# Late modulation chunks on VectorE, and other call sequences, in an eight-core state-space block

### Which function is being tuned?

```python
mod = (silu(c) @ wmod).reshape(4, 6, 1, -1)          # c 4x512, wmod 512x3072
sa, ca, ga, sb, cb, gb = (mod[:, i] for i in range(6))
ga = (2 * (ga >= 0) - 1) * maximum(abs(ga), 0.25)    # gb likewise
h = layernorm(x) * (1 + ca) + sa
x = x + ga * state_space(h)   # projection to 18560 columns, causal conv of 4 taps, silu,
                              # 128 heads in 8 groups with decaying states, gate, RMS norm, out projection
h = layernorm(x) * (1 + cb) + sb
x = x + gb * ffn(h)           # base product, plus 8 low-rank experts, the top 2 of each token
```

### What was edited?

TensorE keeps chunks 0 and 1. For chunks 2 to 5 the host lays the weights out the other way round, `silu(c)` is also loaded as a row that all partitions hold (into unused room of `state`), and VectorE multiplies a 128x512 piece of weights by it and sums along the columns, one call for each of 16 columns of `mod_sb`. The bank is no longer used for them; `mod_shift` adds the 1 to chunk 4. All waits on the sums follow. Beside this, the calls in the prologue, step and closing lists of TensorE, ScalarE, VectorE and GpSimd stand in another sequence; SyncE's list keeps its sequence. GpSimd's `x_times_D` has one wait more.

```diff
             def load_wmod(m):
-                wait_pos(sp, mod_ps, m - 1)
+                if m >= 4:
+                    sp.wait_ge(modcol_done, KT * (m - 3))
+                elif m >= 2:
+                    sp.wait_ge(mod_ps, m - 1)
...
+            def silu_of_row():
+                act.wait_ge(cr_ld, 16)
+                A(silu_row, silu_row, ACT.Silu).then_inc(row_done, 1)
...
-            def late_columns():
-                dve.wait_ge(mod_ps, 6)
-                for m in (2, 3, 5):
-                    V.tensor_copy(mchunk(m), obank[:, m * KT:(m + 1) * KT]).then_inc(modcol_done, 1)
-                V.tensor_scalar(mchunk(4), obank[:, 4 * KT:5 * KT], 1.0, None, ALU.add).then_inc(mod_ready, 1)
+            def mod_column(m, k):
+                dve.wait_ge(row_done, 1)
+                dve.wait_ge(wmod_ld[m % 2][2 * k // KT], 16 * (m // 2 + 1))
+                n = (m - 2) * KT + k
+                wait_pos(dve, modcol_done, n - 1)
+                V.tensor_tensor_reduce(yin[:, n % 2, :], wmod_sb[m % 2][:, k, :], silu_row, 1.0, 0.0, ALU.mult, ALU.add, mod_sb[:, m * KT + k:m * KT + k + 1]).then_inc(modcol_done, 1)
+
+            def mod_shift():
+                dve.wait_ge(modcol_done, 3 * KT)
+                V.tensor_scalar(mchunk(4), mchunk(4), 1.0, None, ALU.add).then_inc(mod_ready, 1)
```

The lists of TensorE for a step of even number, cut to its first part:

```diff
                 if m == 0:
+                    g_transposes(T - 1, 0)
                     project(s)
-                    inter(T, 0)
-                    intra(T, 0)
-                    g_transposes(T - 1, 0)
-                    x_transposes(s + 1 - LAG)
                     x_transposes(s - LAG)
                     gate(T, 0)
+                    scores(T + 1)
+                    intra(T, 0)
+                    inter(T, 0)
+                    g_transposes(T - 1, 1)
+                    project(s + 1)
...
```

GpSimd's prologue list, where it changes:

```diff
-                split(PRO_PIECES[7])
+                prefix_x(0, 0)
                 x_dt(0, 0)
                 x_rest(0, 0)
-                prefix_x(0, 0)
+                split(PRO_PIECES[7])
                 split(PRO_PIECES[8])
                 s_rest(0, 0)
```

More of the change, by code:

```diff
@@ L231, in build @@
         ln_bank = (proj[0], proj[1], xbank, gbank)
-        c_ld, wdt_ld, small_ld, conv_ld, nw_ld, d_ld = (sem(n) for n in ("c_ld", "wdt_ld", "small_ld", "conv_ld", "nw_ld", "d_ld"))
+        c_ld, cr_ld, wdt_ld, small_ld, conv_ld, nw_ld, d_ld = (sem(n) for n in ("c_ld", "cr_ld", "wdt_ld", "small_ld", "conv_ld", "nw_ld", "d_ld"))
         x_ld = [sem(f"x_ld{t}") for t in range(PT + MT)]
@@ L789, in lead @@
                 project(10)
+                project(11)
                 x_transposes(8)
                 x_transposes(9)
+                first_state()
                 scores(0)
[L793 to L796, removed]
             def close():
+                gate(14, 0)
+                gate(14, 1)
                 g_transposes(13, 0)
+                scores(15)
                 inter(14, 0)
-                gate(14, 0)
-                scores(15)
-                gate(14, 1)
-                gate(15, 0)
[L805 to L810, removed]
+                prefix_state(7, 1)
+                out_half(13, 0)
+                inter(14, 1)
+                g_transposes(13, 1)
+                intra(14, 0)
+                tile_state(7, 0)
+                tile_state(7, 1)
+                gate(15, 0)
+                inter(15, 0)
                 intra(14, 1)
@@ L1011, in step @@
                     heads_of(3)
+                    relus(T + 1, 1)
                     gT_head(T - 1, 1)
+                    tap0(s + 2)
+                    silu_bc(s + 3)
+                    x_evac(s + 1 - LAG)
+                    x_head(T, 1)
+                    heads_of(4)
+                    x_head(T + 1, 0)
+                    heads_of(5)
+                    x_evac(s + 2 - LAG)
                     decays(T + 1, 0)
-                    tap0(s + 2)
-                    relus(T + 1, 1)
+                    silu_bc(s + 2)
@@ L1016, in step @@
+                    tap0(s + 3)
+                    silu_bc(s)
                     decays(T + 1, 1)
-                    heads_of(4)
-                    x_evac(s + 2 - LAG)
+                    silu_bc(s + 1)
+                    heads_of(6)
                     s_head(T + 1, 0)
-                    tap0(s + 3)
                     x_evac(s + 3 - LAG)
+                    silu_bc(s + 4)
+                    tap0(s + 4)
                     gate_silu(T, 1)
-                    x_head(T + 1, 0)
@@ L1051, in step @@
+                    tap0(s + 2)
+                    silu_bc(s + 1)
+                    relus(T + 1, 1)
                     x_evac(s + 2 - LAG)
+                    silu_bc(s)
+                    tap0(s + 3)
+                    silu_bc(s + 2)
                     decays(T + 1, 0)
-                    tap0(s + 2)
+                    heads_of(6)
+                    decays(T + 1, 1)
+                    tap0(s + 4)
                     heads_of(4)
-                    relus(T + 1, 1)
+                    silu_bc(s + 3)
@@ L1186, in lead @@
                 split_hi(PRO_PIECES[5])
+                tap0(6)
+                x_evac(4)
                 split_hi(PRO_PIECES[6])
-                x_evac(4)
-                tap0(6)
-                split_hi(PRO_PIECES[7])
-                x_evac(5)
                 tap0(7)
                 tap0(8)
+                x_evac(5)
+                first_relus(0)
                 x_evac(6)
-                first_relus(0)
+                split_hi(PRO_PIECES[7])
+                split_hi(PRO_PIECES[8])
+                split_hi(PRO_PIECES[9])
                 x_evac(7)
@@ L1414, in step @@
                     tap(s, 1)
-                    y_inter(T, 0)
+                    gT_rest(T - 1, 0)
+                    scores_out(T + 1)
+                    tap(s, 2)
+                    tap(s, 3)
                     weigh(T, 1)
                     rest_of(0)
-                    gT_rest(T - 1, 0)
-                    tap(s, 2)
+                    tap(s + 1, 1)
+                    rest_of(1)
+                    y_inter(T, 0)
+                    rest_of(2)
+                    tap(s + 1, 2)
+                    tap(s + 2, 1)
                     prefix_state(g, 1)
-                    tap(s, 3)
+                    tap(s + 2, 2)
+                    y_all(T, 0)
+                    tap(s + 1, 3)
                     y_inter(T, 1)
-                    gT_rest(T - 1, 1)
-                    tap(s + 1, 1)
-                    scores_out(T + 1)
-                    tap(s + 1, 2)
-                    rest_of(1)
-                    tap(s + 1, 3)
-                    y_all(T, 0)
-                    tap(s + 2, 1)
-                    tap(s + 2, 2)
                     tap(s + 2, 3)
                     weigh(T + 1, 0)
-                    rest_of(2)
+                    gT_rest(T - 1, 1)
                     rest_of(3)
+                    tile_state(g, 0)
                     rest_of(4)
-                    tile_state(g, 0)
-                    y_all(T, 1)
                     tap(s + 3, 1)
@@ L1441, in step @@
                     tap(s + 4, 1)
+                    tile_state(g, 1)
+                    y_all(T, 1)
+                    rest_of(5)
                     tap(s + 3, 3)
[L1443 removed]
                     tap(s + 4, 2)
[L1445 removed]
+                    tap(s + 4, 3)
                     rest_of(6)
                     accumulate(T - 1)
[L1448 removed]
                 else:
+                    gT_rest(T - 1, 0)
+                    tap(s, 1)
                     y_inter(T, 0)
+                    scores_out(T + 1)
+                    tap(s, 2)
                     weigh(T, 1)
[L1452 to L1455 removed]
                     tap(s, 3)
[L1457 removed]
                     rest_of(0)
[L1459 to L1460 removed]
                     y_inter(T, 1)
                     tap(s + 1, 1)
+                    rest_of(1)
                     tap(s + 1, 2)
                     tap(s + 1, 3)
[L1465 to L1467 removed]
                     tap(s + 2, 1)
                     tap(s + 2, 2)
+                    y_all(T, 0)
                     tap(s + 2, 3)
+                    gT_rest(T - 1, 1)
+                    tap(s + 3, 1)
+                    tap(s + 3, 2)
+                    tap(s + 3, 3)
+                    rest_of(2)
                     rest_of(3)
                     prefix_state(g + 1, 0)
+                    tap(s + 4, 1)
+                    weigh(T + 1, 0)
                     rest_of(4)
[L1474 to L1475 removed]
                     y_all(T, 1)
[L1477 removed]
                     tap(s + 4, 2)
[L1479 removed]
+                    accumulate(T - 1)
                     tap(s + 4, 3)
+                    rest_of(6)
                     rest_of(5)
[L1482 removed]
             def constants():
@@ L1648, in lead @@
                 tap(1, 2)
+                dt_one()
                 tap(0, 3)
+                tap(1, 3)
+                dt_error()
```

(158 more changed lines are left out.)

280 lines of the change are left out of this document (110 added, 170 removed).

### What did one profiled run look like?

The page is one execution under the profiler, slowest core; times in us unless marked ns, Lnnn a source line. Parts: engine busy times, 40 slices in busy tenths (PEclk is TensorE's granted clock), DMA queues, the critical chain, the costliest instruction groups (busy, mean ns, idle before and its releaser), DMA issues.

```text
span 645.2 us, 9843 instructions; the slowest of 8 cores (641.1 to 645.2 us)
## 1 busy us (share of the span) xinstructions
PE 583.4 (90%) x3372; PEld 323.8 (50%) x3372; DVE 518.1 (80%) x657; ACT 482.5 (75%) x856; POOL 434.2 (67%) x338
## 2 busy tenths in 40 slices
PE   2899879998999899999998999899989999787677
PEld 2666476454545454545454545454545555343333
DVE  4375456899979998999799979997999799635564
ACT  2377566998899878896988698969896989575321
POOL 1036983487588758765977596849684969497643
PEclk9788957999999899999999999999999999798788
DMA  8857321553425342544344433443345253940000
GB/s 225 262 169 235 105 62 67 184 175 132 136 96 193 131 132 99 187 140 132 99 158 140 148 111 119 175 134 97 131 155 171 100 165 106 190 79 0 1 1 33
DMA packets 24960, 83.46 MB, mean 129 GB/s; under 512 B 3408, under 2 KB 4048, under 8 KB 24784
## 3 DMA queue, kind: packets, MB, share of 16 engines
q1 hardware_dynamic: 24064, 82.25, 41.0%
q10 hardware_dynamic: 848, 0.60, 0.4%
HBM read 82.18 MB, written 0.66 MB: 128 GB/s over the span
## 4 chain that ended last, share of the span: by engine, by line
DVE 41%; PE 28%; POOL 15%; issue 11%; DMA 2%; ACT 1%; SPq 0%; DVEq 0%; POOLq 0%; ACTq 0%
DVE z L1271 11%; DVE wo_lo L370 10%; PE bank L703 5%; DVE dec L1323 4%; PE bank L516 4%; PE bank L517 4%; PE bank L518 4%; DVE wg_lo L370 3%; DVE wx_lo L370 3%; POOL g_sb L1814 2%; DVE g_sb L1315 2%; POOL xdt L1785 2%; POOL s_lo L1835 2%; PE bank L582 2%; POOL xall L1806 2%
## 5 line engine op out<-in xcount | busy, mean ns | idle before, releaser
L1271 DVE SCALAR_TENSOR_TENSOR z<-bank,conv_c,z 128x509 f32<-128x509 f32 (+3 forms) x240 | 169.5, 716 | 24.4 <-ACT z L885 21.2
L516 PE MATMUL bank<-hT_hi,wx_hi 128*128 128x512 f16 (+1 forms) x320 | 120.2, 376 | 0.0
L517 PE MATMUL bank<-hT_lo,wx_hi 128*128 128x512 f16 (+1 forms) x320 | 120.1, 375 | 0.0
L518 PE MATMUL bank<-hT_hi,wx_lo 128*128 128x512 f16 (+1 forms) x320 | 119.9, 375 | 0.0
L1835 POOL TENSOR_TENSOR s_lo<-dec,s_hi 128x1024 f16<-128x1024 f32 x32 | 72.8, 2276 | 32.1 <-ACT s_hi L975 32.1
L1842 POOL TENSOR_TENSOR g_sb<-g_sb,sg 128x512 f32<-128x512 f32 x32 | 40.9, 1277 | 67.4 <-DVE g_sb L1315 61.6
L370 DVE SCALAR_TENSOR_TENSOR wo_lo<-raw,nw,wo_hi 128x512 f16<-128x512 f32 x64 | 81.9, 1329 | 0.0
L885 ACT ACTIVATE z<-bank,conv_c 128x512 f32<-128x512 f32 x80 | 60.1, 751 | 28.5 <-PE bank L518 28.5
L958 ACT ACTIVATE dec<-dec,cols 128x128 f32<-128x128 f32 x256 | 77.9, 390 | 0.0
L582 PE MATMUL bank<-wo_hi,gT_hi 128*128 128x512 f16 x128 | 51.5, 402 | 20.5 <-DVE wo_lo L370 19.5
L923 ACT ACTIVATE xall<-bank 128x512 f32<-128x512 f32 x64 | 37.9, 593 | 30.1 <-PE bank L546 28.9
(11 more groups left out here) (179 smaller groups left out, 1415.4 us busy)
## 6 DMA issues: line engine op xcount, KB each, us to landing
raw<-in_w SPq DMA_DIRECT2D x104, 512.0 KB, 4.1
dec<-cum_dram SPq DMA_DIRECT2D x32, 512.0 KB, 4.8
wo_hi<-in_wmod SPq DMA_DIRECT2D x6, 512.0 KB, 6.4
wo_lo<-in_wmod SPq DMA_DIRECT2D x6, 512.0 KB, 8.5
xall<-in_x SPq DMA_DIRECT2D x4, 256.0 KB, 5.9
wg_hi<-in_wb SPq DMA_DIRECT2D x1, 1024.0 KB, 10.5
z<-gate_dram SPq DMA_DIRECT2D x2, 256.0 KB, 9.2
dec<-in_x SPq DMA_DIRECT2D x2, 256.0 KB, 9.6
```

The source lines that it names most:

```text
L516: mm(out_ap, ah, bh, start=(k == 0), stop=False)
L517: mm(out_ap, ah, bl, start=False, stop=False)
L518: last = mm(out_ap, al, bh, start=False, stop=(k == n_k - 1))
L1271: V.scalar_tensor_tensor(z[:, n % 3, s:w], proj[pos % NPB][:, 0:w - s], conv_w(g, j, 3 - s), z[:, n % 3, s:w], op0=ALU.mult, op1=ALU.add). ...
```

### How long did it take before?

| what | value |
|---|---|
| time, median of three runs | 651.22 us (649.65 to 681.47) |
| the profiled execution, its own time | 647.34 us |
| its span on the slowest core | 645.2 us |
| busy: TensorE / VectorE / ScalarE / GpSimd | 583.4 / 518.1 / 482.5 / 434.2 us |
| busy share of the span | 90% / 80% / 75% / 67% |
| chain that ended last | VectorE 41%, TensorE 28%, GpSimd 15%, issue 11% |

### Faster or slower?

The edit saved 6.4% of the run time.

The changed kernel takes 0.936 of the time of the kernel before (95% interval 0.930 to 0.942). That is 608.3 and 609.2 us against about 650 us, so some 41 us are gone. In some executions of any kernel the cores of a die run at a lower granted clock and take longer, and those are left out of every ratio.

A forecast was written before the change was run, and what follows sets the result against it. It took TensorE's modulation sums, with VectorE waiting behind the last pair, to bound the prologue, and nearly full TensorE and VectorE the steps. 13.45 us plus about 2 us, with nothing elsewhere, gave 651.2 - 15 = 636 us, between 623 and 646.

The forecast's parts named there:

- TensorE's 2.7 us of idle time in a pair of steps: Steps: the most another sequence of the same work could win in a pair; it could lose as much; counted as nothing.
- The term put at nothing: Steps: no gain counted for the new sequence, with TensorE busy 63.32 and VectorE 61.52 of 66 us.
- The closing part was counted as nothing: Closing part: no gain counted for the change, with TensorE busy 91.03 of 117 us.
- The 13.45 us of the last two modulation chunks: Prologue: TensorE's sums of these chunks, between the scores and the twelfth projection, taken off the kernel's time in full.
- The step that failed: Prologue: most of VectorE's 16 added products should fit into its idle time, as it is busy 9.65 of 20 us.
- the estimated 12: Prologue: us for VectorE's 16 products over 512 columns, at the 747 ns of a tap over 511 columns.
- the 15 us forecast: Prologue: whole gain, 13.45 us for the last two chunks and about 2 us of the other 7.52 us.
- the move, on which the forecast rested: Prologue: sums of chunks 2 to 5 go from TensorE to VectorE, taking 20.97 us from TensorE, 15 us less in all.

### Why was the prediction wrong?

The prediction was 636 us, a gain of 15 us, between 623 and 646; the gain was about 41 us. The direction was right, the places were not: the gain came mostly from three stretches in which the prediction counted nothing for the new sequence.

**The steps were counted as nothing; they are the largest part.** The prediction said that another sequence of the same work could win at most TensorE's 2.7 us of idle time in a pair of steps, and put zero. The bound was right, and it was reached: a pair went from 66.1 to 63.3 us, with TensorE idle for none of it, and the steps from the first to the fourteenth from 425.7 to 411.0 us. The term put at nothing is worth 14.7 us. With the new step lists alone, prologue, modulation and closing lists as before, the kernel took 0.971 of its time (631.2 us), 2.9 of the 6.4%.

**The main cause is that the new step lists took away TensorE's idle time, which VectorE's load had made.** Before, VectorE was busy 61.6 of the 66.1 us of a pair, and TensorE's waits there (3.1 us in four steps for the lo half of the output weights, the longest 1.9 us) were the sign of it. Moving the output product behind that wait, in TensorE's list alone, gave 0.4%: VectorE held TensorE up at other matmuls instead. Making those splits over 128 of 512 columns in groups 1 to 6, with every call in its old place, took VectorE to 56.5 us a pair and gave 2.3%, with no idle time left on TensorE. So in the old lists the load is the cause. The changed kernel has VectorE at 55.2 us a pair for the same instructions. The time is gone from instructions that fall beside GpSimd's work less than before, splits of weights above all. Groups of VectorE in two pairs of steps, before (270.9 to 401.4 us) and after (256.5 to 383.2 us):

```profile
L1271 DVE SCALAR_TENSOR_TENSOR z<-bank,conv_c,z 128x509 f32<-128x509 f32 (+5 forms) x60 | 42.3, 715 | 2.0 <-ACT z L885 1.3
L370 DVE SCALAR_TENSOR_TENSOR wo_lo<-raw,nw,wo_hi 128x512 f16<-128x512 f32 x16 | 21.0, 1361 | 0.0
...
L370 DVE SCALAR_TENSOR_TENSOR wg_lo<-raw,wg_hi 128x1024 f16<-128x1024 f32 x8 | 14.4, 1805 | 0.0
```

```profile
L1274 DVE SCALAR_TENSOR_TENSOR z<-bank,conv_c,z 128x511 f32<-128x511 f32 (+5 forms) x60 | 42.7, 717 | 8.6 <-ACT z L882 8.1
...
L371 DVE SCALAR_TENSOR_TENSOR wo_lo<-raw,nw,wo_hi 128x512 f16<-128x512 f32 x16 | 13.4, 891 | 0.0
L371 DVE SCALAR_TENSOR_TENSOR wg_lo<-raw,wg_hi 128x1024 f16<-128x1024 f32 x8 | 10.5, 1314 | 0.0
```

A split (`wo_lo`, `wg_lo`) is the lo half of a weight piece, a tap (`z<-bank`) one pass of the convolution. Two pairs of splits before (the timeline, VectorE's rows, then GpSimd's; start us, us):

```profile
417.71 1.61 DVE L370 SCALAR_TENSOR_TENSOR wo_lo<-raw,nw,wo_hi 128x512 f16<-128x512 f32 x2
423.20 3.42 DVE L370 SCALAR_TENSOR_TENSOR wo_lo<-raw,nw,wo_hi 128x512 f16<-128x512 f32 x2
```

```profile
416.94 1.16 POOL L1796 TENSOR_TENSOR xdt_lo<-xdt,xdt_hi 128x512 f16<-128x512 f32 x1
421.14 1.28 POOL L1842 TENSOR_TENSOR g_sb<-g_sb,sg 128x512 f32<-128x512 f32 x1 [3.03 <-DVE g_sb L1315]
422.37 2.12 POOL L1835 TENSOR_TENSOR s_lo<-dec,s_hi 128x1024 f16<-128x1024 f32 x1
424.45 1.61 POOL L1796 TENSOR_TENSOR xdt_lo<-xdt,xdt_hi 128x512 f16<-128x512 f32 x1
```

The pair of splits at 417.71 us, with GpSimd idle from 418.1 us, takes 1.61 us; the pair at 423.20 us, with GpSimd at work until 426.1 us, takes 3.42 us. After the change (the same rows), four splits stand in a hole of GpSimd's list from 403 to 409 us, and taps, which read the bank, stand beside GpSimd's work:

```profile
394.01 2.96 DVE L1274 SCALAR_TENSOR_TENSOR z<-bank,conv_c,z 128x510 f32<-128x510 f32 x4
402.89 2.73 DVE L371 SCALAR_TENSOR_TENSOR wo_lo<-raw,nw,wo_hi 128x512 f16<-128x512 f32 x4
```

```profile
393.71 2.36 POOL L1861 TENSOR_TENSOR s_lo<-dec,s_hi 128x1024 f16<-128x1024 f32 x1 [0.84 <-ACT s_hi L972]
401.68 1.27 POOL L1868 TENSOR_TENSOR g_sb<-g_sb,sg 128x512 f32<-128x512 f32 x1
409.28 2.14 POOL L1861 TENSOR_TENSOR s_lo<-dec,s_hi 128x1024 f16<-128x1024 f32 x1 [6.33 <-ACT s_hi L972]
```

Over two pairs the mean of these splits fell from 1361 to 891 ns, while the taps stayed at 715 and 717 ns. Sorted by what GpSimd did meanwhile, the 16 splits before show the price: the four with GpSimd idle took 0.74 us each, the five with GpSimd at work over 90% of their time 2.12 us (mean). Taps over 509 to 511 columns took 0.74 us with it idle and at work. The Trainium skill says so too (SBUF — State Buffer, Who interferes with whom): a VectorE instruction with two inputs in SBUF contends with a GpSimd instruction that reads SBUF, one with at most one SBUF input, outside VectorE's two-port modes, does not; the splits have two, the taps one and the bank, and the trace agrees.

A lower load is not enough by itself. With the new step lists of TensorE, ScalarE and VectorE but GpSimd's old one, VectorE's instructions took 113.5 us in two pairs instead of 121.6, and yet a pair took 68.3 us and the kernel 2.7% longer than before: VectorE waited up to 3.8 us for GpSimd, and TensorE for VectorE. With GpSimd's new list alone TensorE waited 8.6 us in two pairs for GpSimd, and the kernel took 5.1% longer. So neither part of the new lists gives the gain without the other. How much of it comes from the shorter instructions and how much from waits that the new sequence avoids is not shown, as no run has the new lists with VectorE's old load.

**The closing part was counted as nothing.** Its new lists alone gave 1.4%. From step 13 on, 7.4 us went (medians of the cores): 4.4 us of TensorE's busy time for the same matmuls, at a mean granted clock of 0.94 instead of 0.90, and 2.9 us of its idle time. The new step lists, which also make step 13, shortened the same stretch by 5.9 us by themselves, and all changes together by 13.2 us.

**The 13.45 us of the last two modulation chunks were counted in full; with the old lists they are worth nothing.** Moving the sums to VectorE alone left the time as it was (ratio 1.000, 0.997 to 1.002). The step that failed is that VectorE's products would mostly fit into its idle time. They cost 16.3 us there, not the estimated 12, and they stand ahead of taps that the next transposes wait for; the chain that ended last ran over the products and these taps. With the products cut to 16 of 512 columns the first step began at 104.3 us, against 111.2 us with full products and 109.9 us with the old prologue (medians of the cores), so about 5.6 us of TensorE's freed time can be had if VectorE pays little. Idle time of 10 us in a 20 us window is no free room if the engine's next call is the one that others wait for. With all new lists and the sums still on TensorE the ratio was 0.946, with them on VectorE 0.936: there the move is worth 1.0%, some 6.5 us, of which 4.4 us show in the start of the first step (102.9 and 98.5 us).

**The prologue as a whole gained less than the 15 us forecast:** 10.6 us to the first step (medians of the cores; 8.7 us on the slowest), and more than half of it by another way than the prediction's. With all new lists and the sums still on TensorE the first step began 6.2 us sooner than before, and the prediction had counted nothing for the sequence. By the ratios the sequence is worth about 1.1% there (5.4 less 2.9 less 1.4, what the other two leave) and the move 1.0%. The cores of one execution differ by some 4 us there.

So the 6.4% are, roughly, 2.9 for the sequence of the steps, 1.4 for that of the closing part, 1.1 for that of the prologue and 1.0 for the moved sums. The direction came out right largely by luck: the move, on which the forecast rested, gave nothing with the old lists and 1.0% with the new ones, and the other 5.4% came from what the prediction had counted as nothing.

### What carries over to other kernels?

Where TensorE and VectorE are both busy over 90% of a stage, TensorE's short waits for VectorE are one symptom, and moving one of them only shifts it; look at VectorE's busy time, and at which of its instructions run beside GpSimd. Here those with two SBUF inputs were dear beside GpSimd's work and those that read PSUM were not, so the first belong where GpSimd is idle. The lists of all engines have to change together: one engine's new list alone, or all but one, made this kernel 5.1% and 2.7% slower. A stage in which TensorE idles 4% gave back all of it here, so another sequence of the same calls deserves that much of the range, and work moved to an engine with idle time is free only where none of its next calls is waited for.

### What did the runs show of the hardware?

- The row of `silu(c)`, spread over all partitions by a DMA at the start, goes with a later start of the modulation: TensorE's first matmul waited for its weights until 12.4 us (median of the eight cores) before and 11.8 to 12.6 us in seven other runs without the row; 14.8 us with the modulation alone moved, 14.3 us with the short products and 15.6 us in the changed kernel. That may eat 2 to 3 us of the prologue's gain; no run shows how much of it reaches the first step.
- A split of 128x512 elements took 0.74 us on VectorE with GpSimd idle and 2.12 us (mean of five) beside its work; a tap over 509 to 511 columns, which reads the bank, took 0.74 us in both cases.
- A product over 512 columns with its sum took 0.68 us on VectorE with GpSimd idle, and up to 2.6 us beside GpSimd's splits of weights; the means of the four groups, two in the changed kernel and two with the modulation alone moved, eight products each, were 0.84 to 1.26 us.
- TensorE ran the one-column sums of the last two chunks at the lower level of 1.2 GHz: the granted clock was 0.50 while they ran (13.45 us for two chunks), and had been 0.50 already from 80.3 to 85.8 us, ahead of them, where TensorE stood in a wait of 5.5 us for a tap and was busy 1.8 us. At a granted clock of 1.00 one chunk took 3.46 us. In the steps the clock was 1.00 before and after the change, so it has no part in the gain there.
